# Loads, masks, first keys and semaphore clears moved into the statistics block of a four-layer transformer kernel

### What is the reference?

```python
x = x + L0_xattn(ctx, ctx, layernorm(x), mask_int)          # oproj
x = x + L0_ffn(layernorm(x), router, w1, b1, w2, b2)        # 8 experts, top 2
x = x + L1_xattn(layernorm(x), ctx, ctx, mask_bool)
x = x + L1_ffn(layernorm(x), w_gate, w_up, w_down)          # quantized
x = x + L2_xattn(layernorm(x), ctx, ctx, Wq, bq, Wo, bo)    # causal
x = x + L2_ffn(layernorm(x), base, lora_A, lora_B, router)
x = x + L3_xattn(layernorm(x), ctx, ctx, Wq, bq, Wk, bk, Wv, bv, Wo, bo, mask_int)
x = x + L3_ffn(layernorm(x), gw, gb, w1, b1, w3, b3, w2, b2, shared)  # 32 experts, top 4

def mixture(x):                       # for one token, E experts, K chosen
    y = sum(share[k] * (act(x @ w_in[e_k] + bias[e_k]) @ w_out[e_k] + b2[e_k]) for k in range(K))
```

### Which lines change?

`Pool` no longer clears its semaphores at its end: it puts itself on a list, and the next `norm_statistics` clears the semaphores of all listed pools on GpSimd, in its own block. The loads of that block no longer wait for its fills (except in `lora`). Attention hands it the mask work (`prepare`), which VectorE does after the statistics, and the first two key and value loads, issued by SyncE behind the other loads. The bias of a mixture is loaded in eight pieces by SyncE in `assign_slots`.

```diff
     def __init__(self, nc, stack, layer):
-        self.nc, self.stack, self.layer, self.sems = nc, stack, layer, []
-        stack.callback(self.clear)
+        self.nc, self.stack, self.layer = nc, stack, layer
+        self.held = ExitStack()
+        self.sems = []
+        stack.callback(self.retire)
...
-    def clear(self):
-        if self.sems:
-            with self.nc.Block() as block:
-
-                @block.gpsimd
-                def _(pool):
-                    for s in self.sems:
-                        pool.sem_clear(s)
+    def retire(self):
+        RETIRED.append(self)
...
-def norm_statistics(nc, layer, X, raw, mean, rstd, scale, loads, zeros=(), ones=(), bias_load=None, fresh=False):
+def norm_statistics(nc, layer, X, raw, mean, rstd, scale, loads, zeros=(), ones=(), fresh=False, fill_first=False, first_keys=None, last=None):
...
+    used = list(RETIRED)
+    RETIRED.clear()
     with ExitStack() as stack:
+        for pool_used in used:
+            stack.callback(pool_used.held.close)
...
+                for pool_used in used:
+                    for sem in pool_used.sems:
+                        pool.sem_clear(sem)
                 if zeros or ones:
                     pool.wait_ge(filled, len(zeros) + len(ones))
 
             @block.sync
             def _(sp):
-                if zeros or ones:
+                if fill_first:
                     sp.wait_ge(filled, len(zeros) + len(ones))
                 for dst, src in loads:
                     sp.dma_start(dst, src).then_inc(loaded, 16)
+                if first_keys is not None:
+                    sp.wait_ge(filled, len(zeros) + len(ones))
+                    first_keys(sp)
                 if loads:
                     sp.wait_ge(loaded, 16 * len(loads))
...
+                if last is not None:
+                    if loads:
+                        dve.wait_ge(loaded, 16 * len(loads))
+                    last(c)
 
             @block.scalar
             def _(act):
-                if bias_load is not None:
-                    bias_sb, bias, bias_in = bias_load
-                    act.dma_start(bias_sb[:, :, :].rearrange("p e f -> p (e f)"), bias.partition_broadcast(P)).then_inc(bias_in, 16)
                 act.wait_ge(var_ready, 1)
...
+        def first_keys(sp):
+            load(sp, 0, 0)
+            load(sp, 1, 1)
+
+        norm_statistics(nc, layer, X, raw, mean, rstd, 1.0 if proj else scale, loads, zeros, ones, fresh=fresh,
+                        first_keys=first_keys, last=prepare)
...
+            @block.sync
+            def _(sp):
+                G = E // 8
+                N = bias_sb.shape[2]
+                for g in range(8):
+                    if g >= 2:
+                        sp.wait_ge(entered, 2 * g - 3)
+                    sp.dma_start(bias_sb[:, G * g:G * (g + 1), :].rearrange("p e f -> p (e f)"), bias[G * N * g:G * N * (g + 1)].partition_broadcast(P))\
+                      .then_inc(bias_in, 16)
...
-                dve.wait_ge(bias_in, 16)
+                dve.wait_ge(bias_in, 128)
...
-        norm_statistics(nc, layer, X, raw, mean, rstd, 1.0, loads, zeros=[smb[:, :]])
+        norm_statistics(nc, layer, X, raw, mean, rstd, 1.0, loads, zeros=[smb[:, :]], fill_first=True)
```

More of the change, by code:

```diff
@@ L74, in sem @@
     def sem(self, name):
-        self.sems.append(self.stack.enter_context(self.nc.semaphore(f"{self.layer}_{name}")))
+        self.sems.append(self.held.enter_context(self.nc.semaphore(f"{self.layer}_{name}")))
         return self.sems[-1]
-    def clear(self):
-        if self.sems:
-            with self.nc.Block() as block:
-                @block.gpsimd
-                def _(pool):
-                    for s in self.sems:
-                        pool.sem_clear(s)
+    def retire(self):
+        RETIRED.append(self)
+RETIRED = []
 def constants(nc, x_dram, X, ident, below):
@@ L223, in attention @@
                       (mask_q[:, :], mask[1])]
-        norm_statistics(nc, layer, X, raw, mean, rstd, 1.0 if proj else scale, loads, zeros, ones, fresh=fresh)
         PS = stack.enter_context(nc.psum_tensor(f"{layer}_ps", [P, 8, 512], F32))
@@ L232, in attention @@
         half_b = PS[:, 7, D:2 * D]
-        prepared = m.sem("prepared")
         ctx_in = [m.sem("ctx_in0"), m.sem("ctx_in1")]
@@ L244, in attention @@
         LAST = B - 1
[L247 to L275, removed]
         def turned_in(u, c):
@@ L298, in landed, with prepare, body, load @@
             return 16 * DMAS * ((k - w) // 2 + 1) if known(i) else 8 * DMAS * (k - w) + 16 * DMAS
+        def prepare(c):
+            c.do(nc.vector.scalar_tensor_tensor(nmr[:, :], mean[:, :], -1.0, rstd[:, :], ALU.mult, ALU.mult))
+            if mask_kind in ("int_qk", "int_k"):
+                c.do(nc.vector.tensor_scalar(bias[:, :, :], mask_in[:, :, :], 0.0, MASKED, ALU.is_equal, ALU.mult))
+            elif mask_kind == "causal":
+                c.do(nc.vector.tensor_scalar(bias[:, 0, :], below[:, :], 0.0, MASKED, ALU.is_equal, ALU.mult))
+            else:
+                c.do(nc.vector.tensor_scalar(inv[:, :], below[:, :], -999999.0, None, ALU.mult))
+                c.do(nc.vector.tensor_tensor(bias[:, :, :], mask_in[:, :, :], inv[:, :].unsqueeze(1).to_broadcast([P, B, P]), ALU.mult))
+                c.do(nc.vector.tensor_copy(qm[:, :], mask_q[:, :]))
+            if proj:
+                c.do(nc.vector.tensor_scalar(bqs[:, :], bq_sb[:, :], scale, None, ALU.mult))
+        def body(engine, run):
+            run(-2, 0)
+            run(-1, 1)
+            run(0, 0)
+            run(1, 1)
+            with engine.Fori(1, (B - 2) // 2) as j:
+                run(2 * j, 0)
+                run(2 * j + 1, 1)
+            run(LAST - 1, 0)
+            run(LAST, 1)
+            run(LAST + 1, 0)
+        def load(sp, k, w):
+            if not known(k) or k >= 2:
+                sp.wait_ge(s_done, T4 * (k - 1))
+                sp.wait_ge(v_ready, k - 1)
+            for g in range(HT):
+                sp.dma_start(kM[g * DH:(g + 1) * DH, w, :, g % 2, :], ctxT[one(k), :, :].rearrange("o (t h r) s -> h (o r) t s", t=KD, r=DH)[g])\
+                  .then_inc(ctx_in[w], 16)
+            sp.dma_start(vraw[:, w, :], ctx[one(k), :, :].rearrange("o s d -> (o s) d")).then_inc(ctx_in[w], 16)
+        def first_keys(sp):
[3 more added lines that the diff above has]
+                        first_keys=first_keys, last=prepare)
         with nc.Block() as block:
@@ L303, in _ @@
             def _(sp):
[L304 to L311, removed]
                 def load_experts(j):
@@ L318, in load_experts @@
                         sp.dma_start(w_out_sb[:, e, :, :], w_out[:, e, :, :]).then_inc(weights_in, 16)
-                load(0, 0)
-                load(1, 1)
                 load_experts(0)
                 with sp.Fori(1, B // 2) as j:
-                    load(2 * j, 0)
-                    load(2 * j + 1, 1)
+                    load(sp, 2 * j, 0)
+                    load(sp, 2 * j + 1, 1)
                     load_experts(j)
@@ L1057, in _, with assign_slots @@
                 body(dve, run)
-def assign_slots(nc, layer, combine, chosen, slot, token, tile_expert, below, ident, E, K, TILES):
+def assign_slots(nc, layer, combine, chosen, slot, token, tile_expert, below, ident, E, K, TILES, bias_sb, bias, bias_in):
     with ExitStack() as stack:
@@ L1578, in mixture @@
                 loads.append((rb[:, :], router_bias.partition_broadcast(P)))
-            norm_statistics(nc, layer, X, raw, mean, rstd, 1.0, loads, zeros=[combine[:, :, E + shared:]], bias_load=(bias_sb, bias, bias_in))
+            norm_statistics(nc, layer, X, raw, mean, rstd, 1.0, loads, zeros=[combine[:, :, E + shared:]])
             norm_and_product(nc, layer, X, raw, ident, mean, rstd, rw, logits, XT=XT, small_bias=rb, rows_out=rows_in)
@@ L1584, in mixture @@
                 route_top2(nc, layer, logits, combine, chosen, share, E)
-            assign_slots(nc, layer, combine, chosen, slot, token, tile_expert, below, ident, E, K, TILES)
+            assign_slots(nc, layer, combine, chosen, slot, token, tile_expert, below, ident, E, K, TILES, bias_sb, bias, bias_in)
             if shared:
```

### What did one profiled run look like?

One profiled execution on the slowest core, in us unless ns is written; L12 is line 12 of the kernel. 1 busy time (PEld: TensorE's weight loads), 2 busy tenths in 40 slices (PEclk: granted clock), 3 DMA queues, 4 the chain that ended last, 5 costly groups with the idle time before them and its releaser, 6 DMA issues. The chain is left out here.

```text
span 1689.6 us, 32001 instructions
## 1 busy us (share of the span) xinstructions
PE 1217.6 (72%) x8040; PEld 856.1 (51%) x8041; DVE 1000.8 (59%) x2404; ACT 703.0 (42%) x1377; POOL 653.5 (39%) x832
## 2 busy tenths in 40 slices
PE   2995459998848859957599867499551489898820
PEld 1664337675525524336477555377440257676610
DVE  4894433324759953995388624488548645555444
ACT  2883123432338854755188611388410013333200
POOL 2782032213637710310177510377300016555376
PEclk9997569998869979968799956599855599889855
DMA  4332032213611110021111000334310004435443
GB/s 129 114 117 92 32 100 66 62 56 100 184 34 38 35 57 0 0 69 38 33 38 37 13 12 1 119 135 147 144 51 0 19 15 130 124 117 129 98 125 109
DMA packets 108087, 123.32 MB, mean 73 GB/s; under 512 B 19331, under 2 KB 94956, under 8 KB 106604
## 3 DMA queue, kind: packets, MB, share of 16 engines
q1 hardware_dynamic: 96588, 85.71, 16.1%
q0 software_dynamic: 11136, 30.42, 7.0%
q10 hardware_dynamic: 288, 6.29, 0.9%
HBM read 89.85 MB, written 32.51 MB: 72 GB/s over the span
## 5 line engine op out<-in xcount | busy, mean ns | idle before, releaser
L349 POOL TENSOR_TENSOR a_t<-a_t,a_mx 128x512 f32<-128x512 f32 x256 | 267.2, 1050 | 121.7 <-DVE a_mx L367 115.1
L361 DVE TENSOR_TENSOR a_t<-a_ps,a_bias 128x512 f32<-128x512 f32 x256 | 169.5, 683 | 51.2 <-PE a_ps L493 47.3
L1372 PE MATMUL f_re_ps<-f_w_in,f_re_xT 128*128 x544 | 189.3, 473 | 0.0
L509 PE MATMUL a_ps<-ident,a_p 128*128 128x128 f32 x1024 | 169.7, 289 | 22.5 <-ACT a_p L445 12.3
L437 ACT ACTIVATE a_pT<-a_ps 128x512 f32<-128x512 f32 x256 | 152.7, 597 | 47.4 <-PE a_ps L509 46.8
L445 ACT ACTIVATE a_p<-a_t 128x512 f32<-128x512 f32 x256 | 160.3, 628 | 27.2 <-POOL a_t L349 26.5
L367 DVE TENSOR_REDUCE a_mx<-a_t 128x4 f32<-128x512 f32 x256 | 170.2, 676 | 0.0
L509 PEld LDWEIGHTS a_ps<-ident,a_p 128*128 128x128 f32 x1024 | 109.6, 143 | 87.3 <-issue 73.9
L1255 POOL DMA_INDIRECT f_re_xg<-f_rows_in,f_re_index x136 | 131.4, 966 | 57.8 <-issue 57.7
L1306 DVE TENSOR_TENSOR f_re_hin<-f_re_ps,f_bias 128x256 f32<-128x256 f32 (+1 forms) x136 | 68.5, 503 | 122.8 <-PE f_re_ps L1372 117.8
L1381 PE MATMUL f_re_ps<-f_w_out,f_re_hT 128*128 x512 | 136.3, 387 | 0.0
(11 more groups left out here) (305 smaller groups left out, 2283.8 us busy)
## 6 DMA issues: line engine op xcount, KB each, us to landing
f_rows_out<-f_re_y SPq DMA_DIRECT2D x136, 128.0 KB, 1.7
f_w_out<-in_L_w SPq DMA_DIRECT2D x16, 512.0 KB, 5.5
f_w_in<-in_L_w SPq DMA_DIRECT2D x8, 1024.0 KB, 5.2
a_kM<-in_ctxT SPq DMA_DIRECT2D x256, 16.0 KB, 1.7
a_vraw<-in_ctx SPq DMA_DIRECT2D x32, 128.0 KB, 2.1
f_w_in<-in_L_w SPq DMA_DIRECT2D x8, 512.0 KB, 4.0
f_rows_in<-f_np_xn SPq DMA_DIRECT2D x16, 256.0 KB, 2.1
a_kM<-a_KT SPq DMA_DIRECT2D x256, 16.0 KB, 1.7
```

The costliest lines, as they stand in the source:

```text
L349: nc.gpsimd.tensor_tensor(tc_, tc_, mx[:, c, :].unsqueeze(2).to_broadcast([P, T4, P]), ALU.subtract)\
L361: nc.vector.tensor_tensor(t_sb[:, c, :].rearrange("p (t s) -> p t s", t=T4), ps_s[:, c, :].rearrange("p (t s) -> p t s", t=T4), b.unsqueez ...
L509: last = nc.tensor.transpose(ps_t[turned_in(u, c)][:, t * P:(t + 1) * P], p_sb[:, c, t * P:(t + 1) * P], ident[:, :])
L1372: last = nc.tensor.matmul(PS[:, 2 + u, 0:FG], xT[:, u, d, :], w_in[:, one(expert(1)), d, :].rearrange("p o n -> p (o n)"), start=(d == 0), ...
```

### How fast was the old version?

| what | value |
|---|---|
| median of 3 runs | 1696.18 us (1687.78 to 1696.44) |
| profiled execution, its own time | 1691.36 us |
| its span | 1689.6 us, 32001 instructions |
| mean granted TensorE clock | 0.826 of full speed |
| busy: PE, DVE | 1217.6 us (72%), 1000.8 us (59%) |
| busy: ACT, POOL | 703.0 us (42%), 653.5 us (39%) |
| hardware queue q1 | 96588 packets, 85.71 MB, 16.1% of 16 engines |

### What happened to the run time?

Change in run time: -3.2%.

The changed kernel took 1638.55 us (median of 4 runs, 1635.13 to 1641.46), against 1692.8 us for the kernel before (4 runs, 1687.78 to 1696.44): the ratio is 0.9681, with a 95% interval of 0.964 to 0.9721. The profiled executions have spans of 1689.6 and 1633.2 us, 56.4 us apart, with a mean granted clock of 0.826 and 0.838.

The account below looks back on a forecast made before the run. Between layers no engine is bound by arithmetic: all wait for a small load, semaphore clearing or a block's close. Gains of 14 + 13 + 22 = 49 us, some 4 us given back, gave 1651 us, between 1636 and 1670.

Parts of the forecast that it names:

- What bounds the stretches between layers: Between layers: nothing is bound by arithmetic; every engine waits for a small load, clearing of semaphores or a block's close.
- Clearing: Ends of some thirty helpers: clears moved into statistics blocks, where GpSimd is idle, give about 0.8 us each, 22 us.
- The mixtures' bias: Mixtures' statistics: small loads shared queues with the bias; moving it beside the slot tables saves 9 and 4 us, 13 us.
- Attention: Four attention starts: first eighteen key and value transfers issued in the statistics block bring first scores 14 us earlier in all.
- The clock: Whole kernel: less idle time may lower TensorE's granted clock (0.826 on average), giving some 4 us back.

### Why the prediction held in the total, and where its steps missed

The main cause of the 54 us is the end of the clearing blocks, some 30 us and so over half of it: the kernel before made 331 clears by GpSimd, 71 ns apart in its trace, in 30 blocks of their own, with every other engine idle. With all of them put back the changed kernel took 1667.0 us, 28.4 us over its 1638.6. (That is a difference between medians of two sessions; by the ratios to the kernel before, run in each, it is 33.5 us.) In the changed kernel the clears cost nothing: in each of the eight statistics blocks GpSimd's last clear ends 0.87 us or more before VectorE's last operation there does, even in the block with 71 clears, which take 5.0 us. Second comes the bias taken out of the way of small loads, 14 us; third the earlier start of attention, 8 us, both with 1 to 2 us of clears in them. The profiled executions are 56.4 us apart.

- **What bounds the stretches between layers.** The forecast said: small loads, clears and block ends, no arithmetic. Right. TensorE, VectorE, ScalarE and GpSimd have the same number of instructions before and after, and busy sums within 1%.
- **Clearing, forecast 22 us outside the attention starts and the mixtures' statistics.** The mechanism was right, the size too small: the account of the two traces leaves 27.2 us there, 26.5 of them at ends of helpers. The step that failed took 0.8 us for each of some thirty helpers. It took a bare change of block at 0.5 us, and the changed kernel's trace has 0.28 us where a clearing block took 2.24 us in all; and 24 of the 30 pools stand outside the stretches counted elsewhere, at 1.1 us each. A block with a single clear costs 0.34 us (with one clear at each pool's end the kernel took 1648.8 us, 10.2 us over) and each further clear 0.07 us, so all 30 pools together are worth an estimated 31 us.
- **The mixtures' bias, forecast 13 us.** Measured 13.7 us in the trace (4.2 and 9.5). With the bias back in the statistics block, issued within 10 ns of the first small load, the same two gaps came back with 4.6 and 9.4 us and the kernel took 1656.7 us. The forecast had the small loads share the bias' queues; they have a queue of their own, and what they share is the 16 engines. The Trainium skill, page "DMA: Bandwidth & Descriptors", section "Issuing engines are not separate DMA queues", says that transfers started by ScalarE, SyncE or GpSimd run on the same 16 DMA engines and interleave. The trace agrees: over 6 us in the kernel before, the packets of ScalarE's bias took 96.3% of the time of the 16 engines and those of SyncE's queue 0.2%, and with both issued together the two queues had 95.5% and 1.4% over 10 us, the small packets in between the large ones. That the place beside the slot tables matters too was not forecast: with the bias issued by SyncE behind the landed small loads, the stores of normalized rows waited 8.07 us for it, and the kernel took 1650.2 us.
- **Attention, forecast 14 us (6, 3, 1 and 4).** Measured 8.0 us: 4.0, 3.2, a loss of 1.9, and 2.6. The mechanism was named rightly, the block stays open until SyncE has issued both sequences' keys, but its price was mis-sized where the vector work is short: in the third attention VectorE ended at 801.45 and the attention block started only at 806.75. For the fourth, forecast 4 us, the first score had waited only 1.92 us for values before. With only the first sequence's keys and values issued in the statistics block, the four starts (first statistics operation to first bias addition) took 53.6 us in all instead of 63.2 and the kernel 1631.0 us; with none issued there they took 63.3 us. So at the starts the early keys brought nothing in sum, though that last kernel took 4.5 us more in all, 1643.0 us, and where these lie is not settled. What gained 8 us against the 71.2 us of before is the rest of the move, the loads at once and the mask work in the same block, with two blocks and six clears fewer in each attention; these were not taken apart.
- **The clock, forecast to take 4 us back.** Nothing was seen to be given back, but the sign is not settled. The mean granted clock rose from 0.826 to 0.838, and this alone says little: 1689.6 x 0.826 = 1396 and 1633.2 x 0.838 = 1369 us at full speed, so the 56.4 us that went count for 27. They were idle time at the lower level, half speed, and the mean rises when they go. In the stretches that the change does not touch, the two profiled executions differ by 7.5 us: the product loop of the third layer's feed-forward part (`lora`) is 3.4 us shorter, with 37.2 us of TensorE's busy time in place of 40.6 and a granted clock of 0.71 in place of 0.67; the fourth layer's routed experts are 2.5 us shorter, 1.7 of them in TensorE's busy time; and 1.6 us is a late first gather of GpSimd in the one execution of before, which is no matter of the clock. How much of this is chance a single pair cannot tell: in executions of seven versions of the changed kernel, the changed one included, the product loop of `lora` took anything from 43.6 to 51.9 us, and the version with all clears put back, which idles most, had the shortest. So less idle time did not go with a lower clock there.

The sum was 14 + 13 + 22 - 4 = 45 us and the trace has 8.0 + 13.7 + 27.2 + 7.5 = 56.4 us: 6 us too much for attention, 5 us too little for the clears, and 11.5 us between a clock that was to take 4 and stretches that came out 7.5 shorter. That the first two offset each other is luck. The total fell 12 us under the forecast of 1651 us, inside its range; 3 us of these are the median of before, which was 1696.2 us in the forecast and 1692.8 with its fourth run.

### What carries over to other kernels?

Count what is done while all engines meet. Small sequential housekeeping in a block of its own costs its full length times the number of helpers (here 71 ns times 331, plus about 0.3 us a block), and it is free in a block in which that engine idles anyway and ends before the others. When transfers are moved into an earlier block to hide their latency, their issue time becomes part of that block: move as many issues as fit under the block's longest other work (here nine, which take 4.2 us, and not eighteen). A bulk load belongs where no small load, and no store that frees a buffer, is waited for.

### What did the runs show of the hardware that was not expected?

The same 160 matmul instructions of the product loop of `lora` ran at very different mean granted clocks from version to version. Busy time of the engines in that stretch (PE, PEld, DVE, ACT, POOL, then the granted clock): the kernel with every clear back, the changed kernel, the kernel with one sequence's keys early, and the kernel before.

```profile
966.56:1011.51 44.95, 32.77 (x160) 26.28 (x160) 13.29 (x32) 4.81 (x9) 10.23 (x8) 0.82 0.00 0
```

```profile
947.73:996.12 48.39, 37.23 (x160) 30.16 (x160) 13.28 (x32) 4.81 (x9) 10.24 (x8) 0.71 0.00 1
```

```profile
940.41:992.16 51.75, 40.59 (x160) 32.55 (x160) 13.28 (x33) 4.82 (x9) 10.23 (x8) 0.66 0.00 0
```

```profile
977.65:1030.44 52.79, 40.60 (x160) 32.47 (x160) 13.30 (x32) 4.81 (x9) 10.21 (x8) 0.67 0.00 0
```

VectorE, ScalarE and GpSimd have the same busy time in all four, and TensorE's goes from 32.8 to 40.6 us, as more or less of the stretch runs at each of the clock's two levels of 1.2 and 2.4 GHz (the rows have the mean in parts of the higher one, 0.82 to 0.66). The first and the last stretch hold a clearing block of about 1 us too. A stretch that waits on TensorE in short turns can so move the total by 8 us without any change to it, as much as many an edit does; a comparison of stages in the trace sees the edit, the total alone does not. What sets the clock's level there was not tried.

And one large transfer delays small ones far beyond their size: 83 KB took until 1224.9 us, 9.3 us after the last of them was issued, while 4 MB went through the same engines; alone, in the changed kernel, the same loads were done 2.2 us after the last issue.
